# Issuing a quad's eight row scatters in a row instead of in three groups

### What is the reference?

```python
x = x + tanh(g_xattn) * xattn(layernorm(x), ctx, ctx, ...)   # 16 heads of 8, 64 keys
h = layernorm(x)                                             # the rows that are routed
probs = softmax(h @ router_w + router_b)                     # 8 experts
topk_p, topk_i = top_k(probs, 2)                             # two experts for each token
moe = sum over the two experts e of combine[e] * expert_ffn(h, e)    # width 512, gelu
shared = expert_ffn(h, shared weights) * sigmoid(shared_weight)
x = x + tanh(g_ffn) * layernorm(moe + shared)
```

### What was edited?

The three groups become one: all eight scatters of a quad are issued in the third tile (`u == 2`) of the quad three later, as soon as the last step of the list positions (`rb_step`) stands, and the wait for `att_done` is taken out. The helper `scatter_rows` is unchanged.

```diff
-            def scatter(n, q, par, which):
+            def scatter(q, par):
 
                 need(po, rb_step, q, per=RB_STEPS, total=NQ)
-                need(po, att_done, n - 2)
-                scatter_rows(po, lists, m, par, which)
+                scatter_rows(po, lists, m, par, range(2 * QT))
 
             def step(j):
                 for v in range(2 * QT):
...
                     if u == 2 and exists(q - 3, NQ):
-                        scatter(n, q - 3, 1 - par, range(0, 3))
-                    if u == 3 and exists(q - 3, NQ):
-                        scatter(n, q - 3, 1 - par, range(3, 6))
-                    if u == 0 and exists(q - 4, NQ):
-                        scatter(n, q - 4, par, range(6, 8))
+                        scatter(q - 3, 1 - par)
```

### Where does the old version spend its time?

One profiled execution on the slowest core, in us unless ns is written; L12 is line 12 of the kernel. 1 busy time (PEld: TensorE's weight loads), 2 busy tenths in 40 slices (PEclk: granted clock), 3 DMA queues, 4 the chain that ended last, 5 costly groups with the idle time before them and its releaser, 6 DMA issues. The chain is left out here.

```text
span 839.8 us, 25065 instructions
## 1 busy us (share of the span) xinstructions
PE 687.4 (82%) x8074; PEld 537.3 (64%) x8075; DVE 621.4 (74%) x2328; ACT 523.0 (62%) x1115; POOL 280.5 (33%) x293
## 2 busy tenths in 40 slices
PE   1789999999999999999841049999999999969870
PEld 0365666666666666666530048899999999946550
DVE  5587888888888888888771838766666666628998
ACT  1667778777787777777521025566666666628983
POOL 2000022233322223323266205655555555620000
PEclk9999999999999999999975559999999999989995
DMA  4111102122211222310111842222222222243552
GB/s 122 38 39 39 53 30 70 57 77 77 75 52 53 69 65 77 88 34 33 37 55 60 264 63 64 72 76 76 76 76 76 76 76 76 76 127 103 161 151 90
DMA packets 75728, 64.59 MB, mean 77 GB/s; under 512 B 8320, under 2 KB 62848, under 8 KB 75648
## 3 DMA queue, kind: packets, MB, share of 16 engines
q1 hardware_dynamic: 54448, 33.50, 15.7%
q0 software_dynamic: 8448, 17.45, 6.5%
q10 hardware_dynamic: 12752, 12.58, 4.6%
HBM read 36.22 MB, written 23.09 MB: 71 GB/s over the span
## 5 line engine op out<-in xcount | busy, mean ns | idle before, releaser
L171 POOL DMA_INDIRECT expert_lists<-xn,slots x128 | 124.4, 972 | 330.9 <-PE pair L422 299.2
L1150 ACT ACTIVATE hT<-pair,b1g_c,gate_c 128x256 f32<-128x256 f32 x272 | 138.6, 563 | 93.4 <-PE pair L78 80.3
L1297 POOL DMA_INDIRECT expert_results<-y,dest x136 | 144.1, 1060 | 130.3 <-DVE y L1266 109.3
L1110 PE MATMUL pair<-w,hT 128*128 x1088 | 134.2, 277 | 0.1
L1110 PEld LDWEIGHTS pair<-w,hT 128*128 128x128 f32 x1088 | 126.9, 192 | 2.1 <-issue 1.4
L549 DVE TENSOR_REDUCE mx<-pair 128x16 f32<-128x1024 f32 x64 | 77.9, 1217 | 14.7 <-PE pair L376 13.2
L76 PE MATMUL pair<-rT,w_now 128*128 128x256 f32 x276 | 84.8, 307 | 2.6 <-DVE rT L70 2.6
L872 ACT ACTIVATE prob<-pair 128x1024 f32<-128x1024 f32 x64 | 65.9, 1029 | 21.5 <-PE pair L393 20.6
L1237 DVE CAST w_now<-w 128x1024 fp32r x71 | 50.7, 714 | 38.3 <-issue 37.1
L78 PE MATMUL pair<-rT,w_now 128*128 128x256 f32 x276 | 79.1, 286 | 0.0
L77 PE MATMUL pair<-rT,w_now 128*128 128x256 f32 x276 | 78.9, 286 | 0.0
(11 more groups left out here) (176 smaller groups left out, 1427.7 us busy)
## 6 DMA issues: line engine op xcount, KB each, us to landing
rows<-expert_lists SPq DMA_DIRECT2D x70, 130.0 KB, 2.1
yin<-expert_results SPq DMA_DIRECT2D x16, 512.0 KB, 5.3
x_all<-in_x SPq DMA_DIRECT2D x16, 256.0 KB, 4.3
cT<-in_ctx_T SPq DMA_DIRECT2D x16, 256.0 KB, 2.8
pad_k<-in_mask_BxS_ik SPq DMA_DIRECT2D x16, 256.0 KB, 4.1
xn2T<-x2T ACTq DMA_DIRECT2D x16, 256.0 KB, 2.3
out<-res ACTq DMA_DIRECT2D x7, 512.0 KB, 4.7
expert_results<-y,dest POOLq DMA_INDIRECT x136
```

What stands on the lines that cost most here:

```text
L171: po.indirect_dma_start(lists[:, :], bass.IndirectOffsetOnAxis(ap=m.slots[:, par, t, k:k + 1], axis=0), m.xn2[:, par, t, :], None).then_in ...
L1110: last = pe.matmul(y_ps[par][:, h * D:(h + 1) * D], hT[:, par, c, h * P:(h + 1) * P], w2[:, bass.ds(e, 1), c, :].rearrange("p a d -> p (a ...
L1150: ac.activation(hT[:, par, c, :], h_ps[par][c // 2][:, (c % 2) * SL:(c % 2 + 1) * SL], ACT.Gelu, bias=b1g_c[:, c, bass.ds(e, 1)], scale=ga ...
L1297: po.indirect_dma_start(results[:, :], bass.IndirectOffsetOnAxis(ap=dest[:, par, h, :], axis=0), y[:, par, h, :], None).then_inc(sent[par] ...
```

### How fast was the old version?

| what | value |
|---|---|
| median of 3 runs | 841.34 us (839.58 to 842.91) |
| the profiled execution's own time | 841.63 us |
| its span in the profile | 839.8 us |
| PE (TensorE) busy | 687.4 us, 82% |
| DVE (VectorE) busy | 621.4 us, 74% |
| ACT (ScalarE) busy | 523.0 us, 62% |
| POOL (GpSimd) busy | 280.5 us, 33% |
| scatters on line 171 | x128, 124.4 us busy, 972 ns each |
| idle of POOL before them | 330.9 us, 299.2 of them for the matmuls of line 422 |

### What happened to the run time?

Run time stayed within half a per cent, up by 0.4%.

The changed kernel takes 844.78 us (median of 32 runs, 842.9 to 848.78) against 841.2 us before (32 runs): a ratio of 1.004, 95% interval 1.0031 to 1.0048. It is slower by 3.6 us, small but clear of noise.

What follows compares the result with a forecast made beforehand. In the attention stage TensorE was busy 93.31 of 100 us, GpSimd mostly idle, ScalarE with slack. Removing line 891's waits gave 841.3 - 0.7 = 840.6 us, with no gain in the tail; range 837.8 to 843.8.

Steps and rivals of the forecast that it cites:

- The buffer waits of ScalarE: Attention stage, line 891: its waits for scatters, 15.3 us in ten, cost about 0.6 us plus perhaps a few tenths.
- The tail: Last 24 scatters: already issued in a row, no wait removed; stage still ends some 31.6 us after third last quad's positions.
- The price of the burst: Eight scatters in a row, steady part: stretching each quad by 0.6 us over 13 quads would cost 8 us; not summed.
- read from whom they hold up: Attention stage: scatters cost only through whom they hold up; only ScalarE's line 891 waits, 15.3 us in all.
- The strongest way to slower: Burst beside other transfers and small VectorE work stretches 13 quads by 0.6 us: 849 us; slower by over 0.5%: chance 0.08.

### Why was the prediction wrong?

**What happened.** The change made the kernel 3.6 us slower (844.78 against 841.2 us, ratio 1.004, 1.0031 to 1.0048), because two of the eight scatters of a quad (four tiles) now stand beside casts of VectorE that set when TensorE goes on. While GpSimd issued the eighth scatter (274.96 to 275.92 us), the cast of the row maxima (line 554) took 0.38 us instead of 0.18 us and ended with the issue, and TensorE waited for it; this came in 12 quads of 16, and once more in part (0.26 us). The fourth scatter, beside the cast of the masks (line 734), put VectorE 0.13 us behind. Together a quad took 25.12 us where it took 24.80 us. With the eighth scatter alone put back behind its wait the quad took 24.92 us and the cast 0.18 us; with the cast written as an addition of two tiles, the scatters staying, 24.94 us; with the fourth scatter alone in its new place and the others away from the casts, 24.92 us. With all eight early but none beside a cast it took 24.80 us. 12 to 13 quads x 0.32 us are about 4 us, less 0.6 us for a quad that a ScalarE wait had disturbed before: some 3 us in the profiles' steady part (2.96 us) against 3.6 us between the medians. That the eighth scatter costs through the cast is shown; for the fourth only its place is shown to cost, and how it does stays open.

**The buffer waits of ScalarE.** The prediction said that the waits of the ScalarE activation on line 891 for the scatters would go and give some 0.7 us, 0.6 of them from one quad of 25.39 us. They went: 15.3 us in ten waits became 6.4 us in one. With all eight scatters in two tiles, early, but away from the casts, the kernel took 839.11 against 841.24 us (0.998, 0.9967 to 0.9992), so there was something to gain. Its profile shows 0.59 us of it in the attention stage, where these waits are, which is the size predicted; the rest of the 2 us is not traced to them. Right, as far as shown: the quads ran even again, and the gain was far too small to cover the loss.

**The tail.** The prediction said that the last 24 scatters already run in a row and that the stage would still end some 31.6 us after the third last quad's positions. The starts of the first and the last of these scatters are 30.71 us apart after the change and 30.66 us before. Right.

**The price of the burst.** This is the step that failed. The sum had no term for what the moved scatters meet, and said that the cost is "read from whom they hold up", which it took to be the one instruction that waits for their semaphore. VectorE waits for no scatter's semaphore, and the wait list shows nothing of it; its cast was held all the same, inside the time recorded as busy. The strongest way to slower did name "small VectorE work" and transfers beside the burst, but priced it at 0.6 us for each quad from the one quad that a wait of ScalarE had stretched, gave slower a chance of 0.08, and left it out of the sum. That its kind came true is partly luck, for its price was read from another mechanism: the loss was 0.32 us in each quad, 0.20 from the held cast and 0.12 from the fourth scatter's place. Of the two causes that it named the transfers had no part: three scatters started 5 us earlier without their wait left the quad at 24.80 us, and so did six scatters in a tile and a half.

**What could have been read before.** The profile before had the sign, in the tail, where scatters already ran in a row beside copies. In its timeline:

```profile
437.71 0.96 POOL L171 DMA_INDIRECT expert_lists<-xn,slots  x1 [0.31 <-DVE rt L688]
...
438.23 0.42 DVE L707 COPY weight<-r_m 128x4 f32<-128x4 f32 x1
438.30 0.35 DVE L708 TENSOR_TENSOR weight<-r_m 128x4 f32<-128x4 f32 x1
```

A copy of four elements in each partition takes 0.16 us elsewhere in that trace; this one starts 0.52 us into the issue of a scatter and ends with it, at 438.65 us against 438.67 us. The Trainium skill states the rule, in "SBUF — State Buffer", section "Who interferes with whom": copy, cast and scalar operations of VectorE can, where their operands meet its conditions, use the port pair that it shares with GpSimd, and then one blocks the other for the whole instruction, while reductions never do. The trace agrees on who is held: the cast on line 554 took 0.38 us, and a reduction on line 549 with a whole scatter's issue inside it (243.11 us, the issue from 243.20 to 244.16 us) took 1.22 us, as such reductions do in the kernel before. It does not bear out "whole": in the profile only the later part of an issue held anything, as the last section shows. The page adds, as inferred, that an operation on two tiles takes only the reading side of that pair, and issuing the writing side; written as an addition of two tiles, line 554 took 0.19 us at the same place in the scatter, and the quad 24.94 us.

The waits for the value matmuls, which look like lost time (299.2 us of idle GpSimd), thus had a use: they put each group into a stretch of the tile in which no cast stands. In the third tile three scatters were as many as fit: with a fourth behind them and all waits kept, the cast was held again and the quad took 25.00 us. Nothing shows whether that was meant.

### What carries over to other kernels?

Before moving GpSimd's DMA issues, lay their new times beside VectorE's copies, casts and scalar operations in the timeline, not only beside the instructions that wait for the transfers: a hold of this kind is in no list of waits and shows only as a longer instruction of the same shape. An engine that is idle two thirds of the time can still be one whose instructions must not stand just anywhere. Where a short copy sits on the path between two matmuls, write it in a form that isn't held, or keep the issues clear of it; the issues themselves may come early, as long as they miss the casts.

### What did the runs show of the hardware?

- The hold covers only part of a scatter's issue as the profile shows it. In the kernel after, a scalar operation (line 607) starting 0.44 us into an issue of 0.96 us took its usual 0.16 us, 12 times of 12; once, in the tail, the same line started 0.57 us into an issue, took 0.36 us and ended with it. A cast starting 0.56 us into one ended with it too, 12 times of 12, and one starting 0.08 us into one took 0.18 us.
- Two-source operations were hardly touched: the changed form of line 554 started 0.56 us into an issue in 12 tiles and took 0.19 us in each, where tiles without an issue beside it have 0.19 or 0.20 us. In one tile of the 64 it took 0.27 us, starting 0.04 us before an issue, which stays unexplained; line 708 above was longer right behind a held copy.
- A held operation ended with the issue (275.90 against 275.92 us), so what a hold costs depends on where it starts; here it was 0.20 us. At 12 to 13 times in a run, with the 0.13 us of the other place, it was enough for a clear 0.4%.
